# Holding GpSimd's late mask and weight halves until the step's column sums are done

## What was changed

GpSimd waits in steps 1 to 12, ahead of the late mask and the low half, for the semaphore that VectorE raises after the column sums of group t + 2. ScalarE's outer norm goes from behind the first gelu tile to behind the second, in every step that has one.

```diff
@@ GpSimd
             def step(t, own, masks=False, piece=None, ends=False):
+                if masks or piece is not None:
+                    eng.wait_ge(si_ready, t + 3)
                 if masks:
                     late_mask(t - 1)
                 if piece is not None:
@@ ScalarE
                     gelu(t, l, m)
                     if m == 0 and edges is not None:
                         late_edges(edges)
-                    if m == 0 and ends:
+                    if m == 1 and ends:
                         norm3(t - 3)
                     if m == 1 and piece is not None:
                         late_high_half(piece)
```

## What the kernel has to compute

```python
for l in range(3):                              # first network
    si = x @ attn_w[l, :d]
    sj = x @ attn_w[l, d:]
    scores = si[:, :, None] + sj[:, None, :] + attn_b[l]
    scores = jnp.where(scores >= 0, scores, 0.2 * scores)
    scores = jnp.where(mask, scores, -jnp.inf)
    attn = softmax(scores, axis=-1)
    agg = einsum('bij,bjd->bid', attn, x)
    h = layernorm(x + agg, g1[l], beta1[l])
    ff = gelu(h @ W1[l] + b1[l]) @ W2[l] + b2[l]
    x = layernorm(h + ff, g2[l], beta2[l])
...
x = _layernorm(x + L0(x, adj))                  # then L1, L2, L3, each with such a norm
```

## Baseline

| | |
|---|---|
| Median of three runs | 1819.09 us (1818.14 to 1824.03) |
| Profiled execution | 1827.79 us, span 1825.9 us |
| TensorE busy | 1644.1 us, 90% |
| VectorE busy | 1525.0 us, 84% |
| ScalarE busy | 1276.7 us, 70% |
| GpSimd busy | 926.3 us, 51% |
| Starts of the 12 late masks | 83.26, 119.57, 147.00, 174.27, 201.71, 228.97, 256.41, 283.67, 311.10, 336.45, 361.94, 387.26 us |
| One late mask, one low half (GpSimd) | 1.15 us, 2.31 us |
| The two parts of a high half (ScalarE, in the step at 201.71) | 1.05 us and 1.06 us |
| TensorE busy in 228 to 262 us, and in 398 to 432 us | 31.04 of 34 us, 33.93 of 34 us |

### Its profile

One profiled execution on the slowest core, in us unless ns is written; L12 is line 12 of the kernel. 1 busy time (PEld: TensorE's weight loads), 2 busy tenths in 40 slices (PEclk: granted clock), 3 DMA queues, 4 the chain that ended last, 5 costly groups with the idle time before them and its releaser, 6 DMA issues.

```text
span 1825.9 us, 35130 instructions
## 1 busy us (share of the span) xinstructions
PE 1644.1 (90%) x10748; PEld 1190.4 (65%) x10748; DVE 1525.0 (84%) x4605; ACT 1276.7 (70%) x2753; POOL 926.3 (51%) x650
## 2 busy tenths in 40 slices
PE   3698989999999999999999998998948999999985
PEld 3466666767767776776776665665636777767763
DVE  4488998899888889888889898888868888888872
ACT  2588877877777777777777786776726667677664
POOL 1346655654455554445565664675534445445432
PEclk9799999999999999999999999999979999999997
DMA  8301000010000000000000000000000011010001
GB/s 286 98 24 36 17 23 11 6 35 0 0 0 0 0 0 0 0 0 0 27 29 25 13 24 24 13 24 26 27 6 1 18 36 33 21 36 18 30 24 35
DMA packets 49871, 46.85 MB, mean 26 GB/s; under 512 B 2432, under 2 KB 48176, under 8 KB 49776
## 3 DMA queue, kind: packets, MB, share of 16 engines
q1 hardware_dynamic: 48656, 42.92, 7.6%
q0 software_dynamic: 400, 1.97, 0.3%
q10 hardware_dynamic: 720, 0.81, 0.1%
HBM read 37.29 MB, written 8.39 MB: 25 GB/s over the span
## 4 chain that ended last, share of the span: by engine, by line
PE 53%; DVE 17%; ACT 15%; issue 9%; POOL 4%; DVEq 1%; DMA 1%; ACTq 0%; POOLq 0%
PE bank L981 18%; PE bank L994 16%; DVE junk L1306 4%; PE bank L1088 3%; PE bank L1054 3%; ACT bank L729 3%; ACT gt L727 2%; DVE z L1350 2%; PE bank L1044 2%; DVE gt L1375 2%; PE bank L969 2%; POOL xin L614 2%; PE bank L1064 2%; PE bank L949 2%; ACT z L712 1%
## 5 line engine op out<-in xcount | busy, mean ns | idle before, releaser
L994 PE MATMUL bank<-w2h,gt 128*128 (+1 forms) x3072 | 568.5, 274 | 2.7 <-DVE b1c L1289 2.7
L981 PE MATMUL bank<-ht,w1h 128*128 128x512 f16 x1536 | 463.2, 384 | 63.3 <-DVE gt L1375 62.5
L727 ACT ACTIVATE gt<-bank,b1c 128x512 f16<-128x512 f32 x384 | 262.8, 684 | 263.9 <-PE bank L981 262.9
L994 PE MATMUL bank<-w2l,gt 128*128 (+1 forms) x1536 | 420.2, 274 | 0.0
L1375 DVE TENSOR_TENSOR gt<-bank,gt 128x512 f16<-128x512 f32 x384 | 259.3, 685 | 99.7 <-ACT bank L729 99.5
L994 PEld LDWEIGHTS bank<-w2h,gt 128*128 128x128 f16 x3072 | 301.8, 98 | 58.4 <-DVE b1c L1289 3.1
L479 POOL TENSOR_TENSOR rstd<-ve,half 128x4 f32<-128x4 f32 x96 | 98.0, 1020 | 461.6 <-DVE ve L1340 378.7
L981 PE MATMUL bank<-ht,w1l 128*128 128x512 f16 x768 | 294.1, 383 | 0.0
L981 PEld LDWEIGHTS bank<-ht,w1h 128*128 (+1 forms) x1536 | 147.1, 98 | 177.0 <-issue 39.8
L729 ACT ACTIVATE bank<-bank,b1c 128x512 f32<-128x512 f32 x384 | 251.6, 655 | 0.0
L994 PEld LDWEIGHTS bank<-w2l,gt 128*128 128x128 f16 x1536 | 150.9, 98 | 43.5 <-issue 0.3
(11 more groups left out here) (203 smaller groups left out, 3390.2 us busy)
## 6 DMA issues: line engine op xcount, KB each, us to landing
xs<-in_x SPq DMA_DIRECT2D x16, 512.0 KB, 4.6
xin<-in_x SPq DMA_DIRECT2D x16, 512.0 KB, 3.7
out<-xin SPq DMA_DIRECT2D x16, 512.0 KB, 3.2
adji<-in_adj SPq DMA_DIRECT2D x28, 256.0 KB, 3.7
xin<-in_L_gnn_W SPq DMA_DIRECT2D x8, 512.0 KB, 3.8
gt<-in_L_gnn_W SPq DMA_DIRECT2D x2, 1024.0 KB, 17.8
z<-in_adj SPq DMA_DIRECT2D x4, 256.0 KB, 8.0
hb<-in_L_gnn_W SPq DMA_DIRECT2D x1, 1024.0 KB, 9.2
```

Of the source, the lines that this page charges most:

```text
L727: eng.activation(gt[:, 0, m, :], hid[HID[m]][:, :], ACT.Gelu, scale=1.0 / WS, bias=b1c[:, l, m:m + 1]).then_inc(gh_done, 1)
L981: ins = eng.matmul(hid[HID[m]][:, :], w[:, l, k, m * 128:(m + 1) * 128], ht[own][:, a, k, :], start=(n == 0), stop=(n == 3 * KD - 1))
L994: ins = eng.matmul(pair(ff, g), gt[:, a, k, g * N:(g + 1) * N], w[:, l, k, :], start=(k == 0 and a == 0 and w is w2h and g % 2 == 0), stop ...
```

## On the chip

The edit saved 1.0% of the run time.

| | before | after |
|---|---|---|
| Median | 1821.56 us (6 runs, 1817.86 to 1833.90) | 1807.28 us (6 runs, 1804.35 to 1811.50) |
| Ratio | | 0.9899 (95% interval 0.9867 to 0.993) |
| Span of the profiled execution | 1825.9 us | 1805.5 us |
| VectorE busy | 1525.0 us | 1503.7 us |
| Third block waiting for the first gelu tile, 126 to 330 us, eight times | 21.2 us | 5.0 us |

The kernel is about 1% faster, 14.3 us by the medians, whose own ratio is 0.992 and lies inside the interval. The two profiled executions differ by 20.4 us: 15.6 us lie in the twelve steps with late work, 0.7 us ahead of them, 0.5 us in the rest of the first network, where steps last 24.55 and 24.77 us in turn in both, and 3.7 us behind it, where no code was changed.

A forecast was written before the change was run, and what follows sets the result against it. The prediction took TensorE's wait for VectorE's part of the first gelu tile, behind stretched column sums, as the removable loss, with TensorE's own work as floor: 1819 - 15 - 1 + 1 = 1804 us, range 1798 to 1813 us.

The forecast's parts named there:

- 15 us less in the eight steps with a weight piece: First layer: TensorE's 21.2 us wait nearly vanishes, but each step shrinks only 1.9 us; eight such steps give about 15 us.
- 1 us less in the four with a mask alone: First layer: four steps with GpSimd's mask but no weight piece gain perhaps 0.3 us each, 1 us.
- 1 us back for ScalarE: The +1 in the forecast sum, the only term that adds time.
- The main cause: First layer: GpSimd's mask and weight half stretch VectorE's column sums, losing 2.7 us in a step with a piece.
- what VectorE does next would not be locked out: After the column sums, GpSimd's instructions run beside sums reading a PSUM bank; no new lock expected. If locked out: 1832 us.
- the floor: Masks 27.3 us apart with a piece and 25.4 us without, so TensorE's own work lets through 1.9 us a step.
- the count of steps: TensorE's 21.2 us of waiting for the first gelu tile was spread over eight steps, about 2.65 us each.
- ScalarE, priced at 0 to 4 us: ScalarE's edges start 2 to 3 us later, second gelu about 1 us behind its matmuls; nearly covered, 0 to 4 us in all.
- The moved norm: Later steps: ScalarE's outer norm moved behind the second gelu; TensorE's wait there is for VectorE, so 0 to 1 us.

## Afterwards

### Why the prediction was right, and where it was off

The forecast was 1804 us (1798 to 1813 us): 15 us less in the eight steps with a weight piece, 1 us less in the four with a mask alone, and 1 us back for ScalarE; the kernel took 1807.28 us against 1821.56 us, 14.3 us less, and in the profiled executions the stretch with late work shrank by 15.6 us.

The main cause is the one forecast: GpSimd's late mask and weight half no longer run beside VectorE's column sums. In a step with a piece two sums took 1.18 and 2.34 us in place of 0.41 us, each as long as the GpSimd instruction beside it, and TensorE then waited 2.76 to 3.20 us for VectorE's part of the first gelu tile; after the change every sum of these steps takes 0.41 or 0.42 us and the wait is 0.51 to 0.76 us. With the hold alone, and the norm where it was, the kernel took 1809.44 us against 1828.04 us for the kernel before measured beside it. With the hold ended at the fourth of the eight sums, so that two later ones were stretched to 1.37 and 2.34 us, it took 1840.28 us beside the same 1828.04 us, and all of the gain was gone. So it is the meeting with the sums, not a later start, that costs.

The Trainium skill, page "SBUF — State Buffer", section "SBUF: two separate sides", states that a VectorE instruction with two SBUF inputs contends with a GpSimd instruction that reads SBUF for a port pair, which is "an **exclusive lock**, not a bandwidth split". The traces agree: the column sums, with two SBUF inputs, are stretched to GpSimd's full 2.3 us, and the four sums with one PSUM input, beside the mask and the start of the weight half, take their 1.66 us.

The forecast also held that what VectorE does next would not be locked out: it is not, the reciprocal takes 0.17 us and the PSUM sums 1.66 us, as before.

The step that failed is the floor, the length below which a step can't shrink. The prediction took the 25.4 us of the steps with a mask alone for what "TensorE's own work lets through". Those steps held a stretched sum themselves. TensorE's own work is 24.66 us, the mean of the steps without late work (24.55 and 24.77 us in turn), and the steps with a mask alone fell to 24.6 us. They gave 3.0 us in all where 1 us was forecast, 0.75 us each, which is what one stretched sum costs (0.77 us).

The second miss is the count of steps. The forecast spread the 21.2 us that TensorE waited over eight steps with a piece, 2.65 us each. Seven of those waits were in such steps (20.4 us) and one in a step with a mask alone (0.85 us). The first step with a piece had no wait and no stretched sum: GpSimd's work ended there at 86.50 us, and the sums began at 95.22 us. It could gain nothing, and lost some 0.7 us.

The third miss is ScalarE, priced at 0 to 4 us for all steps because its edges wait for the held mask. The forecast had them 2 to 3 us late. In a step with a piece ScalarE stands idle for 3.51 us and then has edges, gelu, and 2.1 us of weight work in a row, and the step stays at 25.5 us, 0.9 us above the steps with a mask alone, some 6.5 us in the first seven of the steps with a piece. In the eighth, where GpSimd still has its weight half and ScalarE has none, the step takes 24.74 us. That this is ScalarE's wait is also borne out by a kernel in which only the weight half was held: it loses 0.77 us on a sum again and still takes 25.4 us a step, 1811.31 us in all. By the starts of the masks the second to the eighth step with a piece gained 13.3 us, and the four with a mask alone 3.0 us; with the 0.7 us lost in the first that makes the 15.6 us measured. That the total came out so close to the forecast is luck in part: 25.4 us, wrong as TensorE's floor, is close to what ScalarE allows, and the 2 us missed in the four steps with a mask alone stood against 2.4 us too many in the eight with a piece.

The moved norm was forecast at 0 to 1 us. Alone it measured a ratio of 1.0001 (0.9974 to 1.0029), and 0.47 us in one step of the last layer (25.93 to 25.46 us). TensorE's wait in that layer is for VectorE, behind its sums, and ScalarE's idle 2.36 us ahead of the norm lay in the shadow of it but for that 0.47 us.

Nothing in the forecast spoke of TensorE's clock. In a kernel with the first layer of the kernel before (the norm alone moved), the granted clock fell to half at six of the waits of about 3 us, and the stretch with late work then lasted 11.4 us longer, 1.9 us for each fall. The profile of before showed no such fall there, nor did those of the three kernels in which the weight half is held behind all the sums, where the waits are 0.3 to 1.3 us. The Trainium skill, page "TensorE: Matmul & The Clock Gate", section "What's actually happening", says "the default state is throttled, and activity releases the throttle"; the trace agrees, the clock being 0.50 of full right behind the gap and 1.00 again some 4 us later. That such falls are also what spreads the times of before (1817.86 to 1833.90 us, against 1804.35 to 1811.50 us after) is likely but not shown: of 20 more runs of before the four fastest (1817.99 to 1822.25 us) have a mean granted clock of 0.977 to 0.981 and the others 0.967 to 0.976, but no trace says where in them the clock fell.

### What to carry to other kernels

Look for instructions of one form whose longest duration is far above the median (here 0.417 and 2.345 us) and see what GpSimd runs beside them: the loss hides in VectorE's busy time. Place a GpSimd instruction on SBUF data beside VectorE work that reads PSUM, and price what the hold delays: whoever waits for GpSimd's result pays. Take the floor of a step from steps that hold none of the disputed work, and look at each wait before dividing a total by the number of steps.

### What the runs showed of the hardware that was not expected

Meeting costs GpSimd a little too: the weight half took 2.31 us beside column sums and 2.13 us beside the PSUM sums, and the mask 1.27 to 1.42 us when it began in the middle of a sum and 1.15 us otherwise. The weight half, too, began while a sum still ran (at 202.82 us, the sum from 201.97 to 203.15 us), so what it lost may be the wait for that sum's end. And a wait of TensorE of 2.9 to 3.0 us can cost twice: 2.97 us in one execution left the clock full, 2.94 us in another was followed by matmul pairs of 1.03 us in place of 0.60 us, and six such falls made the stretch with late work 11.4 us longer. One came behind a wait of only 2.75 us.
